# First projections: queries and keys computed transposed, 128 weight columns stationary and 256 rows moving

### Which function is being tuned?

```python
# x: 16 x 112 x 1024 (1792 rows), ctx: 16 x 375 x 1024
y = layernorm(x)
hidden = concatenate([ctx, y], axis=1)
q = (y @ Wq.T).reshape(b, 112, 16, 96)
k = (hidden @ Wk.T).reshape(b, 487, 4, 96)
v = (hidden @ Wv.T).reshape(b, 487, 4, 96)
...
x = x + tanh(g_xattn[0]) * (softmax(q @ k / sqrt(96)) @ v) @ Wo.T
...
```

### Which lines change?

Queries and keys are now computed already turned: 128 columns of the weights are the stationary operand and the 256 rows of two tiles move. A block of 128 weight columns holds the 96 columns of one head and a third (32) of a fourth one, so three blocks make four heads. The transposes of the heads, their buffers and their reads fall away; the values keep the old form. Result banks are four where there were three, and two are freed. Stage A is written out in full where it was a loop; 17 blocks to a group of two tiles, with one unpacking step behind each block. Heads go out in five transfers per three blocks, from the sync queue, in runs of 256 rows. In the preparation the weights are fetched in strips that match the blocks (six pieces per row where there were five), and two tiles of rows are normalized there where it was one. In stage B one turning of rows moves from step 11 to step 13.

```diff
-                            for c in range(0, QW, PC):
-                                pieces.append((wa[:, k, c:c + PC], proj_q_p[:, 0, k, c:c + PC], proj_q_p[:, 1, k, c:c + PC], PC, 1))
-                            for c, e, at in ((0, (G - 1) * HD, slice(0, HD)), ((G - 1) * HD, KW, slice(HD, P))):
-                                pieces.append((wa[:, k, QW + c:QW + e], k_chunks[:, 0, k, :, at], k_chunks[:, 1, k, :, at], e - c, G - 1))
...
+                        def strips(c, n, at):
+
+                            heads_of = wa[:, k, c:c + n * KW].rearrange("p (g d) -> p g d", g=n)
+                            return heads_of[:, :, 0:(G - 1) * HD] if at is MAIN else heads_of[:, :, (G - 1) * HD:KW]
...
+                            for c in range(0, KV, 2):
+                                rows_of = slice(c * (G - 1), (c + 2) * (G - 1))
+                                pieces.append((strips(c * KW, 2, MAIN), chunks_of(proj_q_p, 0, k, MAIN)[:, rows_of, :],
+                                               chunks_of(proj_q_p, 1, k, MAIN)[:, rows_of, :], 2, 2 * (G - 1)))
+                            pieces.append((strips(0, KV, LAST), chunks_of(proj_q_p, 0, k, LAST),
+                                           chunks_of(proj_q_p, 1, k, LAST), KV, KV * (G - 1)))
+                            for at in (MAIN, LAST):
+                                pieces.append((strips(QW, 1, at), chunks_of(wkv_p, 0, k, at)[:, 0:G - 1, :],
+                                               chunks_of(wkv_p, 1, k, at)[:, 0:G - 1, :], 1, G - 1))
...
-                            dve.wait_ge(x_loaded[0], 16)
-                            norm_measure(dve, xin[:, 0, :], P, 0)
-                            norm_scaled(dve, xin[:, 0, :], xin[:, 0, :], P, 0).then_inc(y_ready, 1)
+                            for t in range(2):
+                                dve.wait_ge(x_loaded[t], 16)
+                                norm_measure(dve, xin[:, t, :], P, t)
+                                norm_scaled(dve, xin[:, t, :], xin[:, t, :], P, t).then_inc(y_ready, 1)
...
+                                for part in range(2):
+                                    sp.dma_start(qk_s[part, :, G * T:G * T + G - 1, rows(g, GT * P)],
+                                                 heads[0:HD, at, part, :, :]).then_inc(qk_stored[at], 16)
+                                for i in range(G - 1):
+                                    sp.dma_start(qk_s[:, 32 * i:32 * i + 32, G * T + G - 1, rows(g, GT * P)].rearrange("l d r -> d l r"),
+                                                 heads[HD:P, at, :, i, :]).then_inc(qk_stored[at], 16)
...
-                            def project(j, p, t, c):
-                                wait(pe, lo, NC * t + c - 2)
-                                for n, (a, b) in enumerate(PASSES):
+                            def project(n):
+                                g, c = divmod(n, BLOCKS)
+                                wait(pe, lo, n - PR + 1)
+                                for x, (a, b) in enumerate(PASSES):
                                     for k in range(KD):
-                                        last = mm(pr[:, c % 3, 0:KW], yT[:, p, a, k, :], weight(b, k, c),
-                                                  start=(n == 0 and k == 0), stop=(n == 2 and k == KD - 1))
+                                        if c < GT:
+                                            at = slice(c * P, c * P + P)
+                                            last = mm(pr[:, n % PR, 0:KW], yT[:, g % 2, a, k, at], wkv_p[:, b, k, KW:2 * KW],
+                                                      start=(x == 0 and k == 0), stop=(x == 2 and k == KD - 1))
+                                        else:
+                                            w, at = (proj_q_p, c - GT) if c - GT < KO else (wkv_p, c - GT - KO)
+                                            last = mm(pr[:, n % PR, 0:GT * P], w[:, b, k, at * P:(at + 1) * P], yT[:, g % 2, a, k, :],
+                                                      start=(x == 0 and k == 0), stop=(x == 2 and k == KD - 1))
                                 last.then_inc(proj, 1)
...
-                            def head_transposes(j, p, t, c):
-                                bank = (p + c) % 2
-                                pe.wait_ge(lo, NC * t + c + 1)
...
+                            for n in range(GROUPS * BLOCKS):
+                                g, c = divmod(n, BLOCKS)
+                                if c < GT:
+                                    pe.wait_ge(yT_lo, GT * g + c + 1)
+                                project(n)
+                                if turned_at(n) is not None:
+                                    y_turned(turned_at(n))
...
-                    TURN_AT = 11
+                    TURN_AT = 13
```

More of the change, by code:

```diff
@@ L203, in build @@
                         b_done, b_read = sem("z_b_done"), sem("z_b_read")
-                        PC = 2 * KW
+                        MAIN, LAST = slice(0, HD), slice(HD, P)
                         pieces = []
@@ L221, in in_raw, with chunks_of @@
-                        def in_raw(n):
-                            cols, parts = pieces[n][3:]
-                            at = raw[:, n % RING, 0:cols]
+                                pieces.append((w[:, k, :], dst[:, 0, k, :], dst[:, 1, k, :], 1, 1))
+                        def chunks_of(w, part, k, at):
+                            return w[:, part, k, :].rearrange("p (i c) -> p i c", c=P)[:, :, at]
+                        def strips(c, n, at):
+                            heads_of = wa[:, k, c:c + n * KW].rearrange("p (g d) -> p g d", g=n)
+                            return heads_of[:, :, 0:(G - 1) * HD] if at is MAIN else heads_of[:, :, (G - 1) * HD:KW]
@@ new lines, in build @@
+                        for k in range(KD):
+                            for c in range(0, KV, 2):
[7 more added lines that the diff above has]
+                                               chunks_of(wkv_p, 1, k, at)[:, 0:G - 1, :], 1, G - 1))
+                            pieces.append((wa[:, k, QW + KW:WA], wkv_p[:, 0, k, KW:2 * KW], wkv_p[:, 1, k, KW:2 * KW], 1, 1))
@@ L225, in in_raw, with columns @@
+                        def columns(n):
+                            count = 1
+                            for size in pieces[n][0].shape[1:]:
+                                count *= size
+                            return count
+                        def in_raw(n, parts):
+                            at = raw[:, n % RING, 0:columns(n)]
                             return at.rearrange("p (i d) -> p i d", i=parts) if parts > 1 else at
@@ L239, in _ @@
                         def _(sp):
-                            for n, (src, _, _, cols, _) in enumerate(pieces):
+                            for n, (src, _, _, runs, _) in enumerate(pieces):
                                 wait(sp, w_lo, n - RING + 1)
-                                sp.dma_start(raw[:, n % RING, 0:cols], src).then_inc(loaded[n % RING], 16)
+                                if runs == 1 and len(src.shape) == 3:
+                                    src = src.rearrange("p g d -> p (g d)")
+                                sp.dma_start(in_raw(n, runs), src).then_inc(loaded[n % RING], 16)
                             for t in range(2):
@@ L271, in high @@
                                 act.wait_ge(loaded[n % RING], 16 * (n // RING + 1))
-                                act.activation(pieces[n][1], in_raw(n), ACT.Copy, scale=WS).then_inc(w_hi, 1)
+                                act.activation(pieces[n][1], in_raw(n, pieces[n][4]), ACT.Copy, scale=WS).then_inc(w_hi, 1)
                             for n in range(M_PIECES):
@@ L299, in low @@
                                 dve.wait_ge(w_hi, n + 1)
-                                dve.scalar_tensor_tensor(out=dst, in0=in_raw(n), scalar=WS, in1=hi_part,
+                                dve.scalar_tensor_tensor(out=dst, in0=in_raw(n, pieces[n][4]), scalar=WS, in1=hi_part,
                                                          op0=ALU.mult, op1=ALU.subtract).then_inc(w_lo, 1)
@@ L379, in build @@
                     cT = whole.enter_context(nc.sbuf_tensor("cT", [P, 2, 2, KD, S + 1], F16, side="right"))
-                    qk_stored = [nc.alloc_semaphore(name=f"a_qk_stored{i}") for i in range(2)]
+                    qk_stored = [nc.alloc_semaphore(name=f"a_qk_stored{i}") for i in range(3)]
                     v_stored = [nc.alloc_semaphore(name=f"a_v_stored{i}") for i in range(2)]
@@ L405, in split_low @@
                                            ALU.subtract).then_inc(split_lo, 1)
-                    NC = WA // KW
-                    HC = NC - 1
+                    GT = 2
+                    GROUPS = TILES // GT
+                    TRIPLES = (H + KV) // G
+                    BLOCKS = GT + (G - 1) * TRIPLES
+                    PR, HB = 4, 3
+                    W4N = 2 * KD
+                    DEQ_PARTS = 6
```

(181 more changed lines are left out.)

45 lines of the change are left out of this document (7 added, 38 removed).

### Where does the old version spend its time?

How to read it: one execution, slowest core, us unless ns; L and a number is a source line. 1 busy time by engine, 2 the same in 40 slices (tenths; PEclk the granted TensorE clock), 3 DMA queues, 4 the chain that set the end, 5 groups by cost and what they waited for, 6 DMA issues and landing times. The chain is left out here.

```text
span 2212.6 us, 33544 instructions
## 1 busy us (share of the span) xinstructions
PE 2039.8 (92%) x11792; PEld 1189.2 (54%) x11792; DVE 1093.4 (49%) x2004; ACT 774.5 (35%) x1552; POOL 705.7 (32%) x708
## 2 busy tenths in 40 slices
PE   7989999997999999999999959999999847999998
PEld 3456666654555556555555524444444425665665
DVE  4544444454455555545555633344344427566554
ACT  3422222221455555555555621111111124334431
POOL 0000000011455556555556520000000035665752
PEclk9999999999999999999999979999999969999999
DMA  5423333334124222242222352232232165565561
GB/s 170 143 85 92 88 88 90 87 96 103 35 71 102 63 59 62 62 103 65 62 62 67 97 157 62 61 86 71 57 85 72 64 180 175 184 205 187 172 215 52
DMA packets 331369, 223.21 MB, mean 101 GB/s; under 512 B 295152, under 2 KB 301040, under 8 KB 327072
## 3 DMA queue, kind: packets, MB, share of 16 engines
q1 hardware_dynamic: 244224, 195.36, 31.0%
q10 hardware_dynamic: 87072, 26.89, 5.1%
HBM read 170.49 MB, written 51.65 MB: 100 GB/s over the span
## 5 line engine op out<-in xcount | busy, mean ns | idle before, releaser
L816 POOL TENSOR_TENSOR b_probT<-b_exp,b_probT 128x448 f16<-128x448 f32 (+2 forms) x256 | 265.4, 1040 | 308.8 <-ACT b_probT L879 308.8
L404 POOL TENSOR_TENSOR cT<-ctx_raw,cT 128x375 f16<-128x375 f32 x256 | 220.2, 881 | 135.4 <-ACT cT L399 135.4
L634 PE MATMUL a_pr<-proj_q_p,a_yT 128*128 128x384 f16 x1344 | 228.5, 329 | 2.5 <-DVE a_yT L554 2.5
L946 DVE TENSOR_REDUCE b_nmax<-b_mx_ps 112x2 f16<-112x974 f32 x128 | 149.6, 1168 | 123.9 <-PE b_mx_ps L1027 123.9
L1015 PE MATMUL b_kv_ps<-wkv_p,cT 128*128 128x384 f16 (+1 forms) x1152 | 210.8, 325 | 0.0
L1011 PE MATMUL b_kv_ps<-cT,wkv_p 128*128 128x375 f16 x1152 | 199.6, 324 | 9.0 <-PEq L412 9.0
L1052 PE MATMUL b_s_ps<-b_qT,b_kT 96*128 96x448 f16 (+5 forms) x768 | 188.9, 353 | 2.2 <-DMA b_qT<-b_nrow 2.2
L1067 PE MATMUL b_o_ps<-b_probT,b_v 128*128 128x448 f16 (+5 forms) x768 | 187.3, 351 | 3.1 <-POOL b_probT L816 3.1
L877 ACT ACTIVATE b_exp<-b_s_ps 128x448 f32<-128x448 f32 (+2 forms) x256 | 138.1, 540 | 143.6 <-PE b_s_ps L1052 137.5
L634 PEld LDWEIGHTS a_pr<-proj_q_p,a_yT 128*128 128x128 f16 x1344 | 130.3, 99 | 87.1 <-issue 5.9
L1702 PE MATMUL d_f_ps<-d_w_p,d_y3T 128*112 128x512 f16 x768 | 175.8, 383 | 0.0
(11 more groups left out here) (191 smaller groups left out, 2977.6 us busy)
## 6 DMA issues: line engine op xcount, KB each, us to landing
ctx_raw<-in_ctx_t SPq DMA_DIRECT2D x32, 1500.0 KB, 7.8
d_cn_raw<-in_ctx_nat SPq DMA_DIRECT2D x32, 512.0 KB
qk_scratch<-a_heads ACTq DMA_DIRECT2D x28, 480.0 KB, 6.5
b_qT<-qk_scratch SPq DMA_DIRECT2D x32, 336.0 KB, 4.1
o_scratch<-b_o SPq DMA_DIRECT2D x128, 84.0 KB, 1.9
c_oT<-o_scratch SPq DMA_DIRECT2D x28, 384.0 KB, 5.0
d_cn_raw<-in_ctx_nat SPq DMA_DIRECT2D x16, 476.0 KB
x_scratch<-c_x SPq DMA_DIRECT2D x14, 512.5 KB, 4.6
```

Of the source, the lines that this page charges most:

```text
L404: pool.tensor_tensor(cT[:, p, 1, k, 0:S], ctx_raw[:, k, :], cT[:, p, 0, k, 0:S], ALU.subtract).then_inc(split_lo, 1)
L634: last = mm(pr[:, c % 3, 0:KW], yT[:, p, a, k, :], weight(b, k, c), start=(n == 0 and k == 0), stop=(n == 2 and k == KD - 1))
L816: pool.tensor_tensor(pT[0:m, c, 1, :], ex[0:m, i % 2, :], pT[0:m, c, 0, :], ALU.subtract).then_inc(p_lo, 1)
L946: dve.tensor_reduce(nmax[:, 2 * t:2 * t + 2], mx_ps[0:Q, :, 0:SA], AX.X, ALU.max, negate=True).then_inc(topped, 1)
```

### What were the times without the change?

| | before |
|---|---|
| median of 3 runs | 2219.08 us (2218.75 to 2219.87) |
| profiled execution, its time | 2214.46 us |
| its span in the profile | 2212.6 us |
| TensorE busy | 2039.8 us (92%) |
| VectorE busy | 1093.4 us (49%) |
| ScalarE busy | 774.5 us (35%) |
| GpSimd busy | 705.7 us (32%) |
| granted TensorE clock | 0.979 |

### What was predicted before the run?

TensorE was taken as the limit of the first projections, from about 125 to 520 us. The terms summed to 2219 - 47 + 9 = 2181 us; the prediction was 2183 us, range 2168 to 2208.

### Faster or slower?

Change in run time: -3.3%.

The changed kernel takes 2144.67 us (median of four runs, 2143.33 to 2149.91) against 2218.91 us before: ratio 0.9666, 95% interval 0.9649 to 0.9684, 74 us less. Forecast were 2183 us, range 2168 to 2208: the direction was right, the gain twice as large. The profiled execution took 2145.24 us (span 2143.4 us). The profiled one before lay 4.5 us under its median, so the two traces differ by only 69.2 us.

A forecast was written before the change was run, and what follows sets the result against it.

The forecast's parts named there:

- 35 us for the transposes and 12.4 us for their waits: First projections, TensorE: 616 head transposes (35 us) and their waits for VectorE (12.4 us) go, together 47 us.
- The products gain nothing: First projections, TensorE: 2,016 products of 384 columns take 327 us; 336 kept and 2,520 of 256 columns take 326 us.
- The rival: First projections: load not hidden, 0.13 us per product not 0.108, 55 us more, 2236 us; slower by over 0.2%: 0.07.
- the term for what comes ahead of the stage: Preparation before the first projections: weight pieces and second tile's normalization add about 6 and some 3 us, 9 in the sum.
- a sixth weight piece per row: Preparation's weight transfers: six pieces instead of five, 0 to 1.3 us more on each of eight rows, about 6 us.
- a second normalized tile: Preparation: the second tile's normalization, now before the first product, costs some 3 us.

### Why the forecast had the direction and missed the size

**The main cause, shown.** Most of the 74 us is the turning of the heads on TensorE, its time and the waits that it brought. With the old products, the old loop and the old stores, but for each chunk only one transpose of a constant, which waits for no result, the kernel took 2172.4 us against 2218.9: 46.5 us less (43.5 by the ratio). The forecast took 35 us for the transposes and 12.4 us for their waits, 47 us together. That step held.

**But the two parts don't add as the forecast added them.** It took a wait of 12.4 us in the profile for a fixed price. With one transpose per chunk left that still waited for the low float16 part, which VectorE makes of that chunk's result, the kernel took 2208.8 us, 10 us less and not 31: TensorE came earlier to the same low part and waited 34.6 us. Most of the transposes' time lay on top of a wait that the profile did not show, because TensorE was busy through it. The gain is had only where that dependence goes too: in the new form no work on TensorE waits for the result of the product just before it, a product only for the bank that was filled four products earlier, and the trace has 341.17 us busy in a stage of 341.20 us. The sum was right because both parts went together.

**Why VectorE's part came late** has two sources. One is ScalarE, which stood idle behind the stores that it issued 12 times, for 72.6 us in all. Moving these stores to another queue alone gave 2212.7 us, 4 us by the ratio, with 7.7 us of waits; as this wait was 12.4 and 8.9 us in two traces with the same stage A, that run alone shows little. With one waiting transpose per chunk the same move is clear: 34.6 us of waits became 24.2, and 2208.8 us became 2197.4. The Trainium skill, "DMA: Bandwidth & Descriptors", section "Issuing engines are not separate DMA queues", says that initiating DMAs from several engines saves only the sequencer's time to initiate them, usually small beside the DMA itself. Here that time was not small: two issues held ScalarE for 3.68 us and a third for 2.25 us, where the stores of the heads landed 6.5 us after their issue (median). The other source is VectorE's own order: before one of the waits that were left, it waited 2.81 us for its codes and normalized the next tile before it made the low part.

**The products gain nothing: right.** The products of 256 columns follow each other at 0.109 us (96 in one stretch), forecast 0.108. The Trainium skill, "TensorE: Matmul & The Clock Gate", section "Wait — 56ns, not 53.3ns?", gives from start to start the columns over 2.4 GHz plus about 2.5 ns; the estimate from it is 0.109 us for 256 and 0.162 for 384, and the trace agrees with both (0.109 and 0.162). The rival, a weight load of 128 columns that no longer hides behind 256, did not happen: the weight loads are busy 290 us of the stage's 341, and TensorE has no gap.

**What failed first: a line of the diff was left out of the sum.** The turning of the row maxima in stage B moved from step 11 to step 13, and the forecast gave it no price. Before, TensorE waited there 18.0 us in 15 waits. With this number alone in the old kernel the time was 2201.9 us, ratio 0.9936, 14 us; put back alone in the new kernel it cost 12 us, and the 18.0 us of waits returned. Over the whole execution this wait is the longest in total of all of TensorE's; the list that the forecast was made from ended at 600 us, where 1.0 us of it had passed.

**Second: the term for what comes ahead of the stage was too large.** The forecast added 6 us for a sixth weight piece per row and 3 us for a second normalized tile. The first product started 2.4 us later. Before, then after, the last weight piece, the first transposes of rows and, after, those of the second tile:

```profile
115.10 0.52 ACT L272 ACTIVATE wkv_p<-raw 128x384 f16<-128x384 f32 x1 [1.89 <-DMA raw<-in_wa]
...
121.23 1.06 PE L626 MATMUL a_tr<-ident,raw 128*128 128x128 f32 x8 [0.59 <-PEq L178]
```

```profile
112.89 0.52 ACT L297 ACTIVATE wkv_p<-raw 128x384 f16<-128x384 f32 x1 [1.12 <-DMA raw<-in_wa]
...
121.94 1.06 PE L639 MATMUL a_tr<-ident,raw 128*128 128x128 f32 x8 [0.84 <-PEq L178]
...
125.46 1.92 PE L639 MATMUL a_tr<-ident,raw 128*128 128x128 f32 x8 [2.46 <-DVE a_yT L582]
```

The pieces came at 6.38 us per row (6.48 before), and the last of them 2.2 us earlier. The second tile's normalization, priced about right (it ended 3.1 us after the first one's), went mostly into that room, and the stage's first work came only 0.7 us later. The other 1.7 us are the second tile's transposes, which now stand ahead of the first product and had no price. The pieces are more but narrower (at most 576 columns where there were 768), and their bytes are the same; that this is why the chain kept its pace is argued, not shown.

**Third: the gap between the stages.** It went from 9.0 to 3.7 us, and was not in the forecast. In both traces stage B begins just after the last store of stage A has been issued; before, then after (with the stores of the unpacked weights, first and last start):

```profile
521.83 2.12 ACTq L520 DMA_DIRECT2D qk_scratch<-a_heads  x2
...
523.98 3.96 ACTq L525 DMA_DIRECT2D w_scratch<-a_w_out  x2
...
528.42 12.98 PE L1011 MATMUL b_kv_ps<-cT,wkv_p 128*128 128x375 f16 x72 [9.00 <-PEq L412]
```

```profile
469.28 0.82 SPq L522 DMA_DIRECT2D qk_scratch<-a_heads  x2
470.14 1.44 SPq L525 DMA_DIRECT2D qk_scratch<-a_heads  x3
472.04 11.62 PE L1010 MATMUL b_kv_ps<-cT,wkv_p 128*128 128x375 f16 x72 [3.66 <-PEq L447]
...
L504 SPq DMA_DIRECT2D w_scratch<-a_w_out x16: 326/345/427, 150.3 to 449.0; - x16
```

523.98 + 3.96 = 527.94, then 0.48 us; 470.14 + 1.44 = 471.58, then 0.46 us. That the same stores issued from the sync queue left the gap at 8.9 us says that the issuing engine is not the reason. The lines say what is: before, two stores of unpacked weights end the stage, 3.96 us; after, the last of these was issued at 449.0 us, long before the end. The five small stores of the heads take as long to issue as the two large ones did (0.82 + 1.44 us against 2.12), and another 1.5 us is that the heads are ready sooner (2.4 us from TensorE's last work to the first store's issue before, 0.9 us after). This is read from the two traces; no run changed it alone.

**Fourth, smaller: stage A itself gave 53.4 us** where the products, transposes and waits of the forecast make 48. Part of it is that the forecast priced all 616 transposes by a chunk of eight. A key chunk has twelve, and these delay the next product not by 12 x 0.056 = 0.68 us but by 267.69 - 266.79 = 0.90 us, 3 us over 14 chunks (trace before):

```profile
266.79 0.33 PE L649 MATMUL a_ht<-ident,a_nat 128*96 128x128 f16 x3
...
267.69 7.97 PE L634 MATMUL a_pr<-proj_q_p,a_yT 128*128 128x384 f16 x48
```

**The sum by runs.** Transposes with their waits 43 to 47 us, the step in stage B 12 to 17 us. What is left of the 74 us, some 11 to 19 us, is the way from the kernel without waiting transposes to the new one, and no run took it apart: in the traces stage A goes from 349.7 to 341.2 us (70 transposes and 3.2 us of waits that were kept there) and the gap from 9.8 to 3.7 us, 14.6 us together.

### What carries over to other kernels?

Price every line of a diff, the one-number ones too: here a moved step was worth 12 to 17 us, and its wait was the first row of the list of waits over the whole execution. A wait in the profile is what is left after the work in front of it has filled the time, so taking that work away alone may only lengthen the wait (31 us of work bought 10 us); ask what the waiting engine needs, when that is made, and whether the new order still needs it. Computing a result already in the orientation that its reader wants removes the turning and the dependence together.

### What did the runs show of the hardware?

- Weight loads of 128 columns (98 ns each) hid completely behind products of 256 columns: 96 of these in one stretch at 0.109 us, and TensorE busy 341.17 of 341.20 us over all 2,520.
- Issuing stores is not free for the engine that issues: 3.68 us for two stores of 480 KB and 2.25 us for one of 128 KB kept ScalarE from its next copy for 6.08 us. In the changed kernel, from the sync queue, the issue of a 128 KB store took 0.34 us.
- A wait of TensorE can cost more than its length, but its length alone does not say whether: after one of 1.99 us the next 24 products took 5.74 us and not 4.06, part of them at 0.32 us each, the lower of the two clock levels; after one of 3.00 us in the same kernel they took 4.06 us.
